# A recommendation tower on one core: the first tile's products ahead of its neighbour's layers, turned rows among the layers, and own places for the weights

## The chip, the core and the metric

The kernel runs on one core of a Trainium2 chip. The metric is the device time of one execution in microseconds, the median of several runs. Lower is better.

## What is computed

For each of 2048 samples, 27 identifiers pick one row of 128 numbers from each of 27 tables. The dot products of all pairs of these rows (351 of them) and 16 dense numbers go through three layers.

```python
e = jnp.stack([tbl_0[ids[:, 0]], ..., tbl_26[ids[:, 26]]], axis=1)
dot = jnp.einsum('bnd,bmd->bnm', e, e)
z = dot.reshape(-1, 27 * 27)[:, pairs]
h = jnp.concatenate([z, dense_ctx], axis=1)
h = jnp.maximum(h @ W_top1 + b_top1, 0.0)
h = jnp.maximum(h @ W_top2 + b_top2, 0.0)
y = h @ W_top3
```

W_top1 is 367 x 512, W_top2 is 512 x 256, W_top3 is 256 x 1, all in float32.

## The kernel before

The batch is cut into 8 tiles of 256 samples (two halves t of 128). The work of a tile is a chain of named steps, and one list, STEPS, sets in which order TensorE, ScalarE and VectorE go through them. Each engine walks the same list in its own instruction stream and waits on semaphores.

- U(m, n), `onehot_unit`: one of 10 small tables for tile m. VectorE compares the identifiers with the row numbers (`columns`, 8 or 10 compares of 125 x 256, L645, made two units ahead and three ahead in one stretch), TensorE multiplies the table by the result (16 or 20 matmuls, L410 and L412), ScalarE copies the bank out (L544). The ring of compared columns holds 24. The identifiers come by SP's DMA (`load_idsb`, L291) into 8 buffers.
- R(m, t, b), `turn_rows`: the rows of the other 17 tables. GpSimd issues 34 gathers per tile (L391) in nine batches, the last of them (m, 1, 3); TensorE turns a batch of four (L422); ScalarE copies it out (L552). A gather of the next tile waits until its buffer's rows were turned.
- D(m, t, q, half), `dots_half`: dot products, 32 small matmuls (L437, two records each in the trace), eight such steps per tile. VectorE copies the bank of q = 0 (L656) and ScalarE that of q = 1 (L565).
- Then SP alone (`products`, `pairs`): it waits for both copies, stores them to DRAM (two DMAs, L335 and L336), waits for the store, and loads them back as 15 pieces (L276) with the pairs on the partitions. Only behind these does it load more identifiers (`ids_upto`).
- Z(m): ScalarE and VectorE split the loaded numbers in a high and a low part (`pairs_high` L570, `pairs_low` L660).
- H(m, n) four times, G(m, n) twice, S(m): the layers, with three matmuls for each product (high by high, low by high, high by low; L466 to L468). An H reuses one of two banks, so H(m, 2) waits until VectorE took the low part of H(m, 0) (L686).

The last tile's numbers do not go through DRAM: after its products come T and P (`turn_dots` L452, `turn_pairs` L462), then its layers.

The weights are split in high and low parts, five parts in all (`weights_high` L538, `weights_low` L631), at the steps U(1, 5) to U(1, 9). SP loads them raw (`load_weights`): three at once when the tables are done, the fourth and fifth between later loads of identifiers, because the raw parts share three places and wait for an earlier part to be split. The last split must be done before H(0, 0) (`hidden1`).

In the list of before, a tile's ten U and nine R stand first, with Z(m-1) near their end, and then the layers of tile m-1 alternate with the products of tile m. For tile 0 the products alternate with the first five units of tile 1 ("E").

Of the kernel before, what the change touches and what calls it, by code (L numbers as in the profile page):

```python
# [10 lines left out]
def dlrm_tower(nc, dense_t, ids_p, ids_t, tables, w_top1, w_top2, b_top2, w_top3, out):  # L11
# [7 lines left out]
    fp32 = mybir.dt.float32  # L19
# [37 lines left out]
    NIDS = 8  # L57
# [5 lines left out]
    for c in range(1, NC + 1):  # L63
        a = 0
        while a < NF:
# [7 lines left out]
    H1C = H1 // P  # L73
# [7 lines left out]

    EARLY = 5
    PRO = ["U", "R", "U", "R", "U", "R", "U", "U", "R", "R", "U", "R", "U", "U", "R", "U", "R", "U", "R"]
    BODY = [("H", 0), ("D", 0, 0, 0), ("H", 1), "E", ("C",), ("D", 0, 0, 1), ("H", 2), "E", ("D", 0, 1, 0), ("H", 3), "E", ("D", 0, 1, 1),
            ("D", 1, 0, 0), ("G", 0), "E", ("D", 1, 0, 1), ("G", 1), "E", ("D", 1, 1, 0), ("S",), ("D", 1, 1, 1),
            "U", "R", "U", "R", "U", "R", "U", "R", "U", "R", "U", "U", "R", ("Z",), "U", "R", "U", "R", "U", "R"]

    def steps_of(order, m):

# [20 lines left out]
        return [x for x in steps if 0 <= x[1] < NM]  # L110

    STEPS = steps_of(PRO, -1)
    for mm in range(NM + 1):
        STEPS += steps_of([x for x in BODY if mm < NM or x[0] in "HGS"], mm)
    at = STEPS.index(("Z", NM - 1))
    STEPS[at:at + 1] = [("T", n) for n in range((NF + 3) // 4)] + [("P", c) for c in range(len(ZC))]
    STEPS = [x for x in STEPS if x not in (("C", 0), ("C", NM - 1))]

    USE = {x: n for n, x in enumerate(x for x in STEPS if x[0] in "UR")}

# [6 lines left out]
    with ctx:  # L127
        def sb(name, shape, dt):
            return ctx.enter_context(nc.sbuf_tensor(name, shape, dt))
# [13 lines left out]
        work = sb("work", [P, 3 * RAW], fp32)  # L143
        z_hi = sb("z_hi", [P, NZ, MACRO], f32r)
        z_lo = sb("z_lo", [P, NZ, MACRO], f32r)
        h1_hi = sb("h1_hi", [P, H1C, MACRO], f32r)
        h1_lo = sb("h1_lo", [P, H1C, MACRO], f32r)

        with nc.sbuf_tensor("before_weights", [P, 3 * RAW + MACRO * EARLY], fp32) as held:
# [4 lines left out]
        w2_hi = sb("w2_hi", [P, H1C, H2], f32r)  # L154
        w2_lo = sb("w2_lo", [P, H1C, H2], f32r)
        y = sb("y", [1, MACRO], fp32)
        stage = sb("stage", [P, 2, 2 * H2], fp32)
        w3 = sb("w3", [P, H2C], fp32)
        b2 = sb("b2", [P, H2C], fp32)

# [10 lines left out]
        gram = [nc.dram_tensor(f"gram{n}", [P, BB * G], fp32).ap() for n in range(2)]  # L171


        parts = [work[:, H2_AT:H2_AT + 2 * H2], stage[:, 0, :], stage[:, 1, :]]
        W_PARTS = [(parts[c][0:w, 0:H1], w1_hi[0:w, c, :], w1_lo[0:w, c, :], w_top1[c * P:c * P + w, :]) for c, (_, w) in enumerate(ZC)]
        W_PARTS += [(parts[c // 2], w2_hi[:, c:c + 2, :].rearrange("p c h -> p (c h)"), w2_lo[:, c:c + 2, :].rearrange("p c h -> p (c h)"),
                     w_top2[c * P:(c + 2) * P, :].rearrange("(c p) h -> p c h", p=P)) for c in range(0, H1C, 2)]
        NW = len(W_PARTS)

# [98 lines left out]
        @block.sync  # L278
        def _(sp):
            def load_ids(m0, m1, semaphore):  # L280
                sp.dma_start(ids_sb[:, T * m0:T * m1, :],
                             ids_p.rearrange("p (a f) -> p a f", f=NF)[:, T * m0:T * m1, :]).then_inc(semaphore, 16)

            def load_idsb(u):
                if u >= len(UNITS):
                    return
                m, n = UNITS[u]
                if u >= NIDS:

                    sp.wait_ge(onehot_full, FIRST[u - NIDS + 1])  # L290
                sp.dma_start(idsb[0:RP, u % NIDS, :],  # L291
                             ids_t[ON_PE[n]:ON_PE[n] + 1, MACRO * m:MACRO * (m + 1)].to_broadcast([RP, MACRO])
                             ).then_inc(idsb_in[u % NIDS], 16)

            def load_table(n):

                wait(sp, lo_done, n - NRAW + 1)
                if n >= 3:
                    sp.wait_ge(raw_in[(n - 3) % NRAW], 32 * ((n - 3) // NRAW + 1))
                src = tables[ON_PE[n]].rearrange("(p k) d -> p (k d)", k=KTS[n])  # L300
                for p0, p1 in ((0, RP // 16 * 16), (RP // 16 * 16, RP)):
                    sp.dma_start(raw[n % NRAW][p0:p1, 0:KTS[n] * D], src[p0:p1, :]).then_inc(raw_in[n % NRAW], 16)

            def ids_upto(u, sent=[0]):

                while sent[0] <= min(u, len(UNITS) - 1):
                    load_idsb(sent[0])
                    sent[0] += 1

            load_ids(0, 1, ids_in)  # L310
            ids_upto(0)
            for n in range(NO):
                load_table(n)

                ids_upto(UNIT[0, n + 1] if n + 1 < NO else UNIT[0, n] + NIDS)
                if n == NRAW - 1:
                    load_ids(1, NM, ids_rest_in)

            def load_weights(n):

                if n < 3:
                    sp.wait_ge(lo_done, NO)
                else:
                    sp.wait_ge(w_lo_done, n - 2)
                dst, _, _, src = W_PARTS[n]
                if len(src.shape) == 3:
                    dst = dst.rearrange("p (c h) -> p c h", c=2)
                sp.dma_start(dst, src).then_inc(w_raw_in[n], 16)

            def products(m):  # L330


                for q in range(NQ):
                    sp.wait_ge(dot_out[q], T * (m + 1))
                sp.dma_start(gram[m % 2][:, NC * G:BB * G], work[:, 0:NF * G]).then_inc(gram_in, 16)  # L335
                sp.dma_start(gram[m % 2][:, 0:NC * G], work[:, (NF - NC) * G:NF * G]).then_inc(gram_in, 16)  # L336

# [12 lines left out]

            def send(m):

                sp.wait_ge(h_out, (H2C + 1) * (m + 1))
                sp.dma_start(out.rearrange("(m r) o -> m o r", m=NM)[m], y[:, :]).then_inc(y_sent, 16)

            for n in range(3):
                load_weights(n)
            for m in range(NM - 1):
                products(m)
                pairs(m)  # L360
                if m > 0:
                    send(m - 1)
                for n in range(EARLY if m == 0 else 0, NO):
                    if m == 0 and 3 <= n - EARLY + 2 < NW:
                        load_weights(n - EARLY + 2)

                    ids_upto(UNIT[m + 1, n] + NIDS)
            dense(NM - 1)
            send(NM - 2)
            send(NM - 1)  # L370

            sp.wait_ge(y_sent, 16 * NM)
# [385 lines left out]
```

## Time and profile before

| | us |
|---|---|
| median of 3 runs | 394.51 |
| lowest, highest | 391.7, 396.56 |
| the profiled execution | 393.05 |
| its span in the trace | 391.2 |

The span runs from the first to the last instruction of the program; the execution has 1.85 us around it. A timeline row gives the start, the duration, the engine, the line and the operation, and in brackets how long the engine sat idle before it and who ended that. TensorE's matmuls overlap, so the pace of a step is read from the start of one step to the start of the next. SPq is SP's queue, which only waits and issues DMAs.

### The profile page before, as it was taken

What the parts mean: (1) busy time and instruction counts of PE and PEld (TensorE: products, weight loads), DVE (VectorE), ACT (ScalarE), POOL (GpSimd) and SP (SyncE); (2) the same over time, 40 slices, a digit from 0 to 9 for tenths busy, and PEclk for the clock granted to TensorE, in tenths of its full rate; (3) what the DMA queues carried; (4) which work ended last, traced back from release to release, by engine and by line L of the source; (5) the groups of instructions that cost most, each with busy time, mean ns of one, the idle gap of its engine ahead of it and who ended that gap; (6) DMA issues with size and microseconds to landing.
All of it is one profiled execution on the core that took longest, in us unless ns stands there. A gap on an engine that the chain in (4) does not pass through costs nothing.

```text
span 391.2 us, 14346 instructions
## 1 busy us (share of the span) xinstructions
PE 335.7 (86%) x6231; PEld 312.3 (80%) x6231; DVE 254.7 (65%) x758; ACT 186.0 (48%) x269; POOL 267.6 (68%) x279
## 2 busy tenths in 40 slices
PE   0777598875299999899999999999999999999976
PEld 0666597765287998799888998899889987999875
DVE  4478899705641949566783969396929593875241
ACT  2245662463313664256534663377337642665252
POOL 5777778777777777777777777777777777770000
PEclk9878699995879999999999999999999999999999
DMA  6978683367522657354643665266526662540000
GB/s 157 209 203 227 149 154 103 96 185 142 125 68 57 203 100 129 86 186 101 118 111 104 182 111 125 69 211 117 125 59 214 114 130 64 198 109 14 6 2 0
DMA packets 35559, 47.58 MB, mean 122 GB/s; under 512 B 16959, under 2 KB 27735, under 8 KB 35497
## 3 DMA queue, kind: packets, MB, share of 16 engines
q1 hardware_dynamic: 26249, 28.83, 25.0%
q0 software_dynamic: 8704, 17.84, 24.0%
q8 instruction: 49, 0.80, 0.9%
q14 instruction: 13, 0.11, 0.1%
q10 hardware_dynamic: 544, 0.00, 0.1%
HBM read 37.46 MB, written 9.18 MB: 119 GB/s over the span
## 4 chain that ended last, share of the span: by engine, by line
PE 47%; DMA 21%; DVE 19%; SPq 7%; issue 4%; ACT 2%; DVEq 0%
DVE onehot L645 16%; PE dot_ps L437 11%; PE turned L410 9%; PE turned L412 8%; PE h_ps L466 6%; DMA work<-in_tbl_dram 6%; DMA idsb<-in_ids_t_dram 5%; SPq L276 4%; PE h_ps L467 4%; DMA gram<-work 4%; PE h_ps L468 4%; DMA before_weights<-in_tbl_dram 4%; DMA work<-in_W_top_dram 3%; PE turned L422 2%; PE h_ps L509 2%
## 5 line engine op out<-in xcount | busy, mean ns | idle before, releaser
L391 POOL DMA_INDIRECT emb<-in_tbl_dram,ids_sb x272 | 266.9, 981 | 84.3 <-issue 80.8
L645 DVE TENSOR_SCALAR onehot<-idsb,rowid 125x256 fp32r<-125x256 int32 x656 | 202.9, 383 | 60.6 <-DMA idsb<-in_ids_t_dram 39.1
L410 PE MATMUL turned<-onehot,tab_hi 125*128 125x256 f32 x656 | 177.7, 306 | 26.8 <-DVE tab_lo L623 15.4
L412 PE MATMUL turned<-onehot,tab_lo 125*128 125x256 f32 x656 | 169.5, 292 | 0.0
L410 PEld LDWEIGHTS turned<-onehot,tab_hi 125*128 125x128 f32 x656 | 131.3, 200 | 31.6 <-issue 19.4
L412 PEld LDWEIGHTS turned<-onehot,tab_lo 125*128 125x128 f32 x656 | 131.7, 201 | 0.0
L552 ACT COPY emb_t<-turned 128x512 f32<-128x512 f32 x64 | 81.3, 1281 | 0.0
L544 ACT COPY emb_t<-turned 128x256 f32<-128x256 f32 x75 | 51.6, 688 | 58.8 <-PE turned L412 58.8
L437 PE MATMUL dot_ps<-emb_t 128*27 128x27 f32 x4096 | 57.4, 193 | 5.4 <-issue 4.3
L437 PEld LDWEIGHTS dot_ps<-emb_t 128*27 128x27 f32 x4096 | 47.4, 105 | 17.3 <-issue 6.5
L422 PE MATMUL turned<-ident,emb 128*128 128x128 f32 x272 | 42.2, 278 | 6.3 <-DMA emb<-in_tbl_dram,ids_sb 3.2
L466 PE MATMUL h_ps<-z_hi,w_hi 128*128 128x256 f32 (+1 forms) x96 | 30.7, 320 | 10.8 <-DVE w_lo L631 7.8
L422 PEld LDWEIGHTS turned<-ident,emb 128*128 128x128 f32 x272 | 31.9, 142 | 7.6 <-DMA emb<-in_tbl_dram,ids_sb 5.4
L589 ACT ACTIVATE h_hi<-h_ps 128x256 fp32r<-128x256 f32 x32 | 12.6, 392 | 44.2 <-PE h_ps L468 44.2
L656 DVE COPY work<-dot_ps 128x432 f32<-128x432 f32 x16 | 14.8, 925 | 28.6 <-PE dot_ps L437 28.6
L466 PEld LDWEIGHTS h_ps<-z_hi,w_hi 128*128 128x128 f32 (+1 forms) x96 | 18.6, 194 | 12.3 <-issue 8.0
L467 PE MATMUL h_ps<-z_lo,w_hi 128*128 128x256 f32 (+1 forms) x96 | 27.5, 287 | 0.0
L468 PE MATMUL h_ps<-z_hi,w_lo 128*128 128x256 f32 (+1 forms) x96 | 27.4, 285 | 0.0
L686 DVE SCALAR_TENSOR_TENSOR h_lo<-h_ps,h_hi 128x256 fp32r<-128x256 f32 x32 | 13.0, 417 | 15.9 <-ACT h_hi L589 13.1
L596 ACT ACTIVATE work<-h_ps,b 128x256 f32<-128x256 f32 x16 | 7.6, 475 | 31.1 <-PE h_ps L468 31.1
L466 PE MATMUL h_ps<-h_hi,w_hi 128*128 128x256 f32 x64 | 19.6, 307 | 0.9 <-DVE h_lo L686 0.9
L467 PEld LDWEIGHTS h_ps<-z_lo,w_hi 128*128 128x128 f32 (+1 forms) x96 | 18.8, 196 | 0.0
(51 smaller groups left out, 195.5 us busy)
## 6 DMA issues: line engine op xcount, KB each, us to landing
idsb<-in_ids_t_dram SPq DMA_DIRECT2D x80, 125.0 KB
gram<-work SPq DMA_DIRECT2D x7, 864.0 KB
emb<-in_tbl_dram,ids_sb POOLq DMA_INDIRECT x272
gram<-work SPq DMA_DIRECT2D x7, 416.0 KB
work<-in_tbl_dram SPq DMA_DIRECT2D x6, 448.0 KB
work<-gram SPq DMA_DIRECT2D x77, 27.0 KB
before_weights<-in_tbl_dram SPq DMA_DIRECT2D x3, 448.0 KB
before_weights<-in_tbl_dram SPq DMA_DIRECT2D x1, 560.0 KB
```

Source lines behind the costliest of these rows:

```text
L276: engine.dma_start(zt[p:p + n, k, :].rearrange("p (s g) -> p s g", s=S), gram_piece(m, piece)).then_inc(zt_in, 16)
L391: nc.gpsimd.indirect_dma_start(out=emb[:, tile, n, :], out_offset=None, in_=tables[f], in_offset=bass.IndirectOffsetOnAxis(ap=ids_sb[:, T ...
L410: nc.tensor.matmul(bank[:, 0:MACRO], tab_hi[0:RP, CHUNK0[n] + k, :], onehot[0:RP, c % RING, :], start=(k == 0), stop=False)
L412: nc.tensor.matmul(bank[:, 0:MACRO], tab_lo[0:RP, CHUNK0[n] + k, :], onehot[0:RP, c % RING, :], start=False, stop=(k == KTS[n] - 1)).then_ ...
L422: last = nc.tensor.transpose(turned[use % NTB][:, q * P:(q + 1) * P], emb[:, tile, n, :], ident[:, :])
L437: last = nc.tensor.matmul(dot_ps[q][ROW * s:ROW * s + NF, g * NF:(g + 1) * NF], one, one, start=True, stop=True)
L466: nc.tensor.matmul(bank, w_hi, x_hi, start=first, stop=False)
L467: nc.tensor.matmul(bank, w_hi, x_lo, start=False, stop=False)
L468: return nc.tensor.matmul(bank, w_lo, x_hi, start=False, stop=final)
L544: nc.scalar.copy(dst, turned[USE[("U", m, n)] % NTB][:, 0:MACRO]).then_inc(turned_out, 1)
L552: nc.scalar.copy(emb_t[:, t * P:(t + 1) * P, 4 * b:4 * b + 4].rearrange("d p f -> d f p"), turned[USE[("R", m, t, b)] % NTB][:, :].rearran ...
L645: nc.vector.tensor_scalar(onehot[0:RP, c % RING, :], idsb[0:RP, u % NIDS, :], rowid[KTS[n]][0:RP, k:k + 1], None, ALU.is_equal).then_inc(o ...
```

## The change

The list of steps is made anew, and the raw weights get places of their own.

- For tile 1, its first products D(1, 0, 0, *) stand ahead of tile 0's layers, directly behind the units and Z(0).
- In each tile from 1 on, R(m, 1, 1), R(m, 1, 2) and R(m, 1, 3) stand among the layers of tile m-1 and the products of tile m, and no longer between the units. D(m, 1, ...) comes behind G(m-1, 1).
- Z(1) to Z(6) stand behind the seventh unit of the next tile, one R earlier than before; Z(0) stands behind the tenth.
- All five raw weight parts are loaded in one go, the first into `work` as before and four into the place that h1 takes later. The five identifier loads for units 18 to 22 are issued ahead of the first store of products.

```diff
-    BODY = [("H", 0), ("D", 0, 0, 0), ("H", 1), "E", ("C",), ("D", 0, 0, 1), ("H", 2), "E", ("D", 0, 1, 0), ("H", 3), "E", ("D", 0, 1, 1),
-            ("D", 1, 0, 0), ("G", 0), "E", ("D", 1, 0, 1), ("G", 1), "E", ("D", 1, 1, 0), ("S",), ("D", 1, 1, 1),
-            "U", "R", "U", "R", "U", "R", "U", "R", "U", "R", "U", "U", "R", ("Z",), "U", "R", "U", "R", "U", "R"]
+    FIRST_D = [("D", 0, 0, 0), "E", ("D", 0, 0, 1), "E", ("D", 0, 1, 0), "E", ("D", 0, 1, 1), ("D", 1, 0, 0), "E", ("D", 1, 0, 1), "E",
+               ("D", 1, 1, 0), ("D", 1, 1, 1)]
+    UNITS_ROWS = ["U", "R", "U", "R", "U", "R", "U", "R", "U", "R", "U", "U", ("Z",), "U", "U", "R", "U"]
+    PRODUCTS = [("H", 0), ("D", 0, 0, 0), ("H", 1), ("D", 0, 0, 1), ("C",), ("R", 1, 1), ("H", 2), ("D", 0, 1, 0), ("H", 3), ("D", 0, 1, 1),
+                ("R", 1, 2), ("G", 0), ("R", 1, 3), ("G", 1), ("D", 1, 0, 0), ("D", 1, 0, 1), ("S",), ("D", 1, 1, 0), ("D", 1, 1, 1)]
+    UNITS_ROWS_0 = [x for x in UNITS_ROWS if x != ("Z",)] + [("Z",)]
+    PRODUCTS_1 = [("D", 0, 0, 0), ("D", 0, 0, 1), ("C",), ("R", 1, 1), ("H", 0), ("H", 1), ("D", 0, 1, 0), ("H", 2)] + PRODUCTS[8:]
...
-    for mm in range(NM + 1):
-        STEPS += steps_of([x for x in BODY if mm < NM or x[0] in "HGS"], mm)
...
+    STEPS += steps_of(FIRST_D, 0)
+    for mm in range(NM - 1):
+        STEPS += steps_of(UNITS_ROWS if mm else UNITS_ROWS_0, mm) + steps_of(PRODUCTS if mm else PRODUCTS_1, mm + 1)
...
+        with nc.sbuf_tensor("before_layers", [P, H1C * 2 * MACRO], fp32) as held:
+            raw_weights = [held[:, 2 * H2 * n:2 * H2 * (n + 1)] for n in range(H1C * MACRO // H2)]
...
-        parts = [work[:, H2_AT:H2_AT + 2 * H2], stage[:, 0, :], stage[:, 1, :]]
+        parts = [work[:, H2_AT:H2_AT + 2 * H2]] + raw_weights
...
-                if n < 3:
+                if n == 0:
+
                     sp.wait_ge(lo_done, NO)
-                else:
-                    sp.wait_ge(w_lo_done, n - 2)
...
-            for n in range(3):
+            for n in range(NW):
                 load_weights(n)
+
+            ids_upto(UNIT[1, EARLY - 1] + NIDS)
...
-                    if m == 0 and 3 <= n - EARLY + 2 < NW:
-                        load_weights(n - EARLY + 2)
```

The instructions at three places show how the lists come out; lines of the changed kernel are up to 9 higher for the same statement.

On SP, before, this stands behind the load of tile 0's pieces (work<-gram): six loads of identifiers (idsb), the fourth weight part, and the fifth.

```order
L276 DMA work<-gram 27x4x64 x3
L291 DMA idsb<-in_ids_t_dram 125x256 x6
L328 DMA work<-in_W_top_dram 128x2x256
L291 DMA idsb<-in_ids_t_dram 125x256
L328 DMA stage<-in_W_top_dram 128x2x256
L291 DMA idsb<-in_ids_t_dram 125x256 x3
```

In the changed kernel SP issues this, from the last table on: eight loads of identifiers, all five weight parts, five more loads of identifiers, and then the store of tile 0's products.

```order
L300 DMA idsb<-in_ids_t_dram 125x256 x8
L335 DMA work<-in_W_top_dram 128x512
L335 DMA before_layers<-in_W_top_dram 128x512
L335 DMA before_layers<-in_W_top_dram 112x512
L335 DMA before_layers<-in_W_top_dram 128x2x256 x2
L300 DMA idsb<-in_ids_t_dram 125x256 x5
L342 DMA gram<-work 128x1728
L343 DMA gram<-work 128x832
```

Two weight parts and the identifiers of unit 18 have moved from behind tile 0's store and loads to the front of them.

On ScalarE, before, this is the end of the units of tile 1 and the start of tile 0's layers (w1_hi and w2_hi are the weights' high parts, z_hi the pairs', h1_hi a layer's, emb_t the turned rows or units):

```order
L538 CAST w1_hi<-stage 112x512
L552 COPY emb_t<-turned1 128x4x128
L544 COPY emb_t<-turned2 128x256
L538 CAST w2_hi<-work 128x512
L552 COPY emb_t<-turned3 128x4x128
L544 COPY emb_t<-turned0 128x256
L538 CAST w2_hi<-stage 128x512
L552 COPY emb_t<-turned1 128x4x128
L589 ACTIVATE h1_hi<-h_ps0 128x256
```

and in the changed kernel:

```order
L545 CAST w2_hi<-before_layers 128x512
L559 COPY emb_t<-turned1 128x4x128
L551 COPY emb_t<-turned2 128x256
L545 CAST w2_hi<-before_layers 128x512
L577 CAST z_hi<-work 128x768
L559 COPY emb_t<-turned3 128x4x128
L596 ACTIVATE h1_hi<-h_ps0 128x256
L596 ACTIVATE h1_hi<-h_ps1 128x256
L596 ACTIVATE h1_hi<-h_ps0 128x256
L596 ACTIVATE h1_hi<-h_ps1 128x256
L572 COPY work<-dot_ps1 128x16x27
L559 COPY emb_t<-turned0 128x4x128
```

The pairs' split z_hi now stands behind the last weight part, and the copies of turned rows (128x4x128) that stood ahead of the layers' h1_hi stand behind them.

On TensorE, before, R(7, 1, 3), the last turned rows of all, stands ahead of H(6, 0):

```order
L410 MATMUL turned2<-onehot,tab_hi 128x256
L412 MATMUL turned2<-onehot,tab_lo 128x256
L422 MATMUL turned3<-ident,emb 128x128 x4
L466 MATMUL h_ps0<-z_hi,w1_hi 128x256
L467 MATMUL h_ps0<-z_lo,w1_hi 128x256
L468 MATMUL h_ps0<-z_hi,w1_lo 128x256
```

and in the changed kernel between the last matmuls of G(6, 0) and the first of G(6, 1):

```order
L473 MATMUL h_ps0<-h1_hi,w2_hi 128x256
L474 MATMUL h_ps0<-h1_lo,w2_hi 128x256
L475 MATMUL h_ps0<-h1_hi,w2_lo 128x256
L429 MATMUL turned3<-ident,emb 128x128 x4
L473 MATMUL h_ps1<-h1_hi,w2_hi 128x256
L474 MATMUL h_ps1<-h1_lo,w2_hi 128x256
L475 MATMUL h_ps1<-h1_hi,w2_lo 128x256
```

All of H(6, *), D(7, 0, ...) and G(6, 0) have moved ahead of the last turned rows; G(6, 1), D(7, 1, ...) and S(6) still follow.

## Rows read from the trace of the kernel before

**Rows 1.** The page: span and busy time of each engine.
```profile
span 391.2 us, 14346 instructions
PE 335.7 (86%) x6231; PEld 312.3 (80%) x6231; DVE 254.7 (65%) x758; ACT 186.0 (48%) x269; POOL 267.6 (68%) x279
```

**Rows 2.** SP's timeline: issue time, time taken, line, DMA, count.
```profile
87.20 4.31 SPq L291 DMA_DIRECT2D idsb<-in_ids_t_dram  x6
91.57 1.89 SPq L328 DMA_DIRECT2D work<-in_W_top_dram  x1
...
127.55 0.36 SPq L335 DMA_DIRECT2D gram<-work  x1
...
141.00 10.85 SPq L291 DMA_DIRECT2D idsb<-in_ids_t_dram  x10
...
334.96 0.35 SPq L335 DMA_DIRECT2D gram<-work  x1
```

**Rows 3.** PE's timeline: start, duration, line, operation, count [idle before, releaser].
```profile
92.51 0.55 PE L410 MATMUL turned<-onehot,tab_hi 125*128 125x256 f32 x1 [7.25 <-DVE onehot L645]
...
108.46 0.55 PE L466 MATMUL h_ps<-z_hi,w_hi 128*128 128x256 f32 x1 [7.78 <-DVE w_lo L631]
...
156.58 0.39 PE L466 MATMUL h_ps<-z_hi,w_hi 128*128 128x256 f32 x1 [0.47 <-DVE h_lo L686]
```

**Rows 4.** VectorE's timeline, first two tiles.
```profile
81.92 0.69 DVE L631 TENSOR_TENSOR w_lo<-work,w_hi 128x512 fp32r<-128x512 f32 x1 [3.43 <-ACT w_hi L538]
92.01 2.33 DVE L645 TENSOR_SCALAR onehot<-idsb,rowid 125x256 fp32r<-125x256 int32 x8 [9.40 <-DMA idsb<-in_ids_t_dram]
...
127.02 12.39 DVE L645 TENSOR_SCALAR onehot<-idsb,rowid 125x256 fp32r<-125x256 int32 x40 [3.77 <-PE turned L412]
144.76 2.60 DVE L645 TENSOR_SCALAR onehot<-idsb,rowid 125x256 fp32r<-125x256 int32 x8 [5.35 <-DMA idsb<-in_ids_t_dram]
...
148.15 8.05 DVE L645 TENSOR_SCALAR onehot<-idsb,rowid 125x256 fp32r<-125x256 int32 x26
```

**Rows 5.** ScalarE's timeline, tile 0's copied products and the fourth weight part.
```profile
88.67 0.83 ACT L570 CAST z_hi<-work 128x768 fp32r<-128x768 f32 x1 [3.94 <-DMA work<-gram]
...
103.85 0.62 ACT L538 CAST w_hi<-work 128x512 fp32r<-128x512 f32 x1 [6.89 <-DMA work<-in_W_top_dram]
```

**Rows 6.** GpSimd: the gathers in the groups by line (busy, mean ns | idle before).
```profile
L391 POOL DMA_INDIRECT emb<-in_tbl_dram,ids_sb x272 | 266.9, 981 | 84.3 <-issue 80.8
```

**Rows 7.** GpSimd's timeline: the last gather.
```profile
351.65 0.95 POOL L391 DMA_INDIRECT emb<-in_tbl_dram,ids_sb  x1 [0.30 <-issue]
```

**Rows 8.** Table by stretch: PE, PEld, DVE, ACT, POOL busy, PEclk, DMA share, GB/s.
```profile
354.00:355.00 1.00, 1.00 (x11) 1.00 (x10) 1.00 (x5) 0.79 (x2) 0.00 (x0) 1.00 0.11 16
355.00:356.00 1.00, 1.00 (x10) 1.00 (x9) 0.74 (x3) 0.96 (x1) 0.00 (x0) 1.00 0.00 0
...
108.00:111.00 3.00, 2.54 (x38) 2.35 (x41) 0.31 (x1) 0.24 (x1) 2.39 (x3) 0.50 0.30 92
...
127.00:139.40 12.40, 12.40 (x108) 12.40 (x107) 12.38 (x40) 8.71 (x11) 9.35 (x11) 1.00 0.57 181
```

**Rows 9.** PE's timeline of the last tile, from its last turned rows on.
```profile
356.84 0.60 PE L422 MATMUL turned<-ident,emb 128*128 128x128 f32 x4
357.20 0.36 PE L466 MATMUL h_ps<-z_hi,w_hi 128*128 128x256 f32 x1
...
364.24 1.20 PE L437 MATMUL dot_ps<-emb_t 128*27 128x27 f32 x112
366.10 0.31 PE L437 MATMUL dot_ps<-emb_t 128*27 128x27 f32 x16 [0.66 <-issue]
366.34 0.39 PE L466 MATMUL h_ps<-h_hi,w_hi 128*128 128x256 f32 x1
...
367.96 0.74 PE L437 MATMUL dot_ps<-emb_t 128*27 128x27 f32 x64
...
373.50 3.11 PE L452 MATMUL turned<-ident,work 128*64 128x128 f32 x27 [1.03 <-issue]
```

More of the change, by code:

```diff
@@ L112, in dlrm_tower @@
     STEPS = steps_of(PRO, -1)
-    for mm in range(NM + 1):
-        STEPS += steps_of([x for x in BODY if mm < NM or x[0] in "HGS"], mm)
-    at = STEPS.index(("Z", NM - 1))
-    STEPS[at:at + 1] = [("T", n) for n in range((NF + 3) // 4)] + [("P", c) for c in range(len(ZC))]
-    STEPS = [x for x in STEPS if x not in (("C", 0), ("C", NM - 1))]
+    STEPS += steps_of(FIRST_D, 0)
+    for mm in range(NM - 1):
+        STEPS += steps_of(UNITS_ROWS if mm else UNITS_ROWS_0, mm) + steps_of(PRODUCTS if mm else PRODUCTS_1, mm + 1)
+    STEPS += [("T", n) for n in range((NF + 3) // 4)] + [("P", c) for c in range(len(ZC))]
+    STEPS += steps_of([x for x in PRODUCTS if x[0] in "HGS"], NM)
     USE = {x: n for n, x in enumerate(x for x in STEPS if x[0] in "UR")}
@@ L156, in dlrm_tower @@
         y = sb("y", [1, MACRO], fp32)
-        stage = sb("stage", [P, 2, 2 * H2], fp32)
         w3 = sb("w3", [P, H2C], fp32)
@@ L171, in dlrm_tower @@
         gram = [nc.dram_tensor(f"gram{n}", [P, BB * G], fp32).ap() for n in range(2)]
-        parts = [work[:, H2_AT:H2_AT + 2 * H2], stage[:, 0, :], stage[:, 1, :]]
+        parts = [work[:, H2_AT:H2_AT + 2 * H2]] + raw_weights
         W_PARTS = [(parts[c][0:w, 0:H1], w1_hi[0:w, c, :], w1_lo[0:w, c, :], w_top1[c * P:c * P + w, :]) for c, (_, w) in enumerate(ZC)]
-        W_PARTS += [(parts[c // 2], w2_hi[:, c:c + 2, :].rearrange("p c h -> p (c h)"), w2_lo[:, c:c + 2, :].rearrange("p c h -> p (c h)"),
+        W_PARTS += [(parts[NZ + c // 2], w2_hi[:, c:c + 2, :].rearrange("p c h -> p (c h)"), w2_lo[:, c:c + 2, :].rearrange("p c h -> p (c h)"),
                      w_top2[c * P:(c + 2) * P, :].rearrange("(c p) h -> p c h", p=P)) for c in range(0, H1C, 2)]
```

## The prediction

> **What bounds the kernel now.** I read the page first, then the groups by line, the timelines of each engine, and the table by stretch. TensorE is busy for 335.7 of 391.2 us [rows 1], and from the second tile on it goes from step to step with waits of about half a microsecond, of which the last row of the group is one [rows 3]. A busy TensorE need not be the bound, so I looked for what the tiles wait for.
>
> The store of each tile's products marks its end on SP: 127.55 us for tile 1, 334.96 us for tile 6 [rows 2]. That is 207.4 us for five tiles, 41.5 us each. For the last tile the first turning of products, at 373.50 us [rows 9], is the mark, 38.5 us later. I call these marks M1 to M7; M1 to M7 is 245.95 us, and M7 to the end is 17.7 us.
>
> Three things compete.
> - GpSimd: 272 gathers take 266.9 us, and nearly all of the 84.3 us between them is issue, no wait for anyone [rows 6]. They run one after the other until 352.60 us [rows 7]. No order of steps makes them end earlier.
> - The loop over SP: mark, store, 15 loads, and identifiers only at 141.00 us [rows 2]. VectorE waits 5.35 us for these, until 144.76, and then makes compares without a break (8, the pairs' low part, 26) until 156.2 us [rows 4], where TensorE waits 0.47 us for a low part that stands behind them [rows 3].
> - TensorE's own work.
>
> Ahead of tile 1's mark there are two long waits: 7.25 us before 92.51 and 7.78 us before 108.46 us [rows 3]. The first ends with compares that waited 9.40 us for identifiers [rows 4], whose loads SP issued at 87.20 us, behind the store and the pieces [rows 2]. The second ends with a weight's low part. The fourth weight part was issued at 91.57 us [rows 2], and ScalarE idled 6.89 us until it was there, at 103.85 us [rows 5].
>
> **The first tile.** Both waits lose their cause, as the identifiers of units 18 to 22 and all weights are issued before the store. What is late next is VectorE. From its first weight part, at 81.92 us [rows 4] and unmoved, the changed kernel gives it five weight parts, the compares of units 18 to 21 (8 + 10 + 8 + 8) and the pairs' low part, ahead of H(0, 0). A compare costs 12.39 / 40 = 0.31 us, a weight part 0.69, the pairs about 0.85 (from 147.36 to 148.15, rounded up) [rows 4]: 34 x 0.31 + 5 x 0.69 + 0.85 = 14.8 us, so H(0, 0) starts at about 96.8 us and not at 108.46: 11.7 us earlier. The pairs themselves are there at 88.67 us [rows 5], so they don't decide. TensorE has D(1, 0, 0, *) and R(1, 1, 1) to do in the wait; by these it comes to a stop for some 4 to 5 us.
>
> From H(0, 0) to M1 before took 127.55 - 108.46 = 19.1 us. Two D steps leave this stretch (0.72 us each: 128 pieces from 364.24 to 366.34 without the wait of 0.66, halved [rows 9]) and two R enter (0.36 each, 356.84 to 357.20 [rows 9]): 18.4 us. So M1 comes at about 115.2 us, 12.3 us earlier. Bounds: 113 if TensorE's clock stays up, 119 if weights or identifiers land late. The new loads before the store share the DMA engines with the gathers; I give that nothing, as they are issued right behind the tables, long before 81.92 us, when the first of them is split.
>
> On the clock: after its wait of 7.78 us TensorE had a granted clock of 0.50 (1.2 GHz) from 108 to 111 us [rows 8]. The stretch of 19.1 us holds this slow start. The Trainium skill, "TensorE: Matmul & The Clock Gate", section on HAM oscillation, says that waits for data between bursts of matmuls send the clock back to half, so that each burst starts cold. By it the new wait before H(0, 0) costs the same slow start; with a clock that stays up, those 3 us at half speed would be 1.5 us shorter. I keep the slow start.
>
> **The loop, six times.** Three sets of turned rows, 0.36 us each, move from between the units to the layers. Between the units they cost nothing where TensorE waits for compares anyway; among the layers one of them fits in the 0.47 us wait for the low part. The new order also puts other work between a copied bank and its next use, which removes waits like the 0.66 us [rows 9]. Per loop that is between -0.5 and +0.8 us; I take +0.2, so +1 us for six. Z moves by one R on ScalarE and VectorE; the pairs' split keeps its place behind the same compares, so I give it nothing. M7 by this count: 115.2 + 245.95 + 1 = 362.2 us.
>
> **The last tile and the gathers.** Before, 16.66 us lie between the last turned rows and M7 (356.84 to 373.50). H(6, *), three D up to 364.24 us, the fourth D (0.72) and G(6, 0) (366.34 to 367.96) now lie ahead of them: 7.04 + 0.72 + 1.62 = 9.4 us [rows 9]. So M7 stands 7.3 us behind the last turned rows. These cannot start before the last gather has landed. It is issued until 352.60 us [rows 7], bytes still move in the slice from 354 and none in the next [rows 8], so 354.8 us is the gate. M7 by this count: 362.1 us.
>
> The two counts meet. As the later one decides, I take 362.5 us: 11.0 us less than 373.50. The rest of 17.7 us is unchanged. The span is 380.2 us, the execution 382.1 us with the 1.85 us around it. The profiled execution of 393.05 us lies 1.5 us under the median of the runs; with about half of that added I predict 383.0 us.
>
> Does GpSimd keep its pace? From 127 to 139.4 us VectorE was busy for 12.38 of 12.40 us, and GpSimd for 9.35 of them, 75% [rows 8]; over its whole run it is 266.9 of 351 us, 76% [rows 6]. The Trainium skill, "SBUF — State Buffer", section on the two separate sides, says that some VectorE instructions lock GpSimd out of a shared port for their whole length. By that rule more tightly packed compares would push the gate of 354.8 us back; these rows show no such effect, and I leave it where it is. Each R still comes more than 15 us before GpSimd needs its buffer: with M1 at 115 us, R(2, 0, 0) is done at about 117 us, and the gathers of tile 3 begin 170 gathers before the end, at 352.6 - 170 x 1.29 = 133 us (351 / 272 = 1.29 us each).
>
> **Rivals.**
> 1. The start gains and the loops give it back. For it: the moved rows could stand in the open in every loop (+0.8 us), and R(m, 1, 1) to R(m, 1, 3) can now hold up layers where a gather is late. If TensorE then idles and starts at 1.2 GHz as at 108 us, a loop costs 1 to 2 us more. Against it: TensorE stays behind GpSimd until the last tiles. Tile 2's gathers end at about 133 us by the count above, and its last turned rows come 7.3 us ahead of M2, at about 151 us. Price: 6 x 0.8 to 6 x 2, M7 at 367 to 374 us, the execution at 386.6 to 394 us. Likewise if the fourth weight part stays late.
> 2. The change doesn't do what it says in the first tile: VectorE still waits there for a weight part or identifiers, as five weight loads and five loads of identifiers now go out together. H(0, 0) at 104 us would put M7 at 369 us and the execution at 389 us.
> 3. Slower than before: the loop over SP grows. From the mark to the identifiers it is 13.45 us in tile 1 (127.55 to 141.00 [rows 2]). The loop is now the only thing that paces tiles 2 to 6, so a longer store or slower pieces go straight to the end. From 11 / 6 = 1.9 us more per loop on, all is lost; at 3.1 us the kernel is 2% slower, at 402 us. Against it: the bytes and their order within a loop are the same.
>
> **Chances.** Forecast, both counts within 4 us: 0.70. Rivals 1 and 2: 0.24. Rival 3: 0.06. A measurement of this kernel can tell about 2% from no change: 386.6 to 402.4 us. So faster 0.70, same 0.24, slower 0.06. The low end of the range is the gate with a fast run, 380 us; the high end takes in most of rivals 1 and 2, 390 us.
>
> **What would show it.** The last gather ends within 2 us of 352.6 us and the last turned rows start at 354.8 to 356 us. H(0, 0) starts near 97 us, with VectorE's pairs' low part as releaser. SP's store comes at about 115 us for tile 1 and 323 us for tile 6 (before 334.96 - 12.3 + 5 x 0.2). M7 follows the last turned rows by 7.3 us. I am wrong if TensorE waits in the first tile for a DMA, if a loop is over 1 us longer than before, or if the gathers wait for turned rows.

## The result and the profile after

The changed kernel takes 388.43 us (median of 5 runs, 388.14 to 390.55), the kernel before 395.23 us (5 runs beside it, 391.7 to 396.56). The ratio is 0.985, with an interval from 0.981 to 0.989: a gain of 1.5%, where 383.0 us was predicted. The profiled execution took 390.55 us, its span is 388.7 us. Some executions of these kernels are disturbed and some per cent longer; all ratios leave them out, and where the profile of an experiment fell in one, only the places of its waits are used.

The page of the kernel after: the span and the busy times, which answer to [rows 1], and the queue that brings one engine's instructions (packets, MB, share).

```profile
span 388.7 us, 14346 instructions
PE 336.7 (87%) x6231; PEld 310.5 (80%) x6231; DVE 255.7 (66%) x758; ACT 188.3 (48%) x269; POOL 267.1 (69%) x279
...
q8 instruction: 49, 0.80, 0.9%
```

Every engine does the same work as before, in 2.5 us less. The third line matters below. The timelines of TensorE, SP and GpSimd after answer to [rows 2, 3, 7, 9].

```profile
96.21 0.58 PE L473 MATMUL h_ps<-z_hi,w_hi 128*128 128x256 f32 x1 [3.69 <-DVE z_lo L667]
...
113.61 0.25 PE L444 MATMUL dot_ps<-emb_t 128*27 128x27 f32 x6 [1.26 <-issue]
...
156.34 0.36 PE L444 MATMUL dot_ps<-emb_t 128*27 128x27 f32 x23 [1.44 <-issue]
...
361.55 0.60 PE L429 MATMUL turned<-ident,emb 128*128 128x128 f32 x4
...
363.51 1.24 PE L444 MATMUL dot_ps<-emb_t 128*27 128x27 f32 x126
...
367.20 1.10 PE L444 MATMUL dot_ps<-emb_t 128*27 128x27 f32 x108 [1.45 <-issue]
369.33 1.03 PE L459 MATMUL turned<-ident,work 128*64 128x128 f32 x4 [1.03 <-issue]
```

```profile
114.92 0.35 SPq L342 DMA_DIRECT2D gram<-work  x1
...
157.81 0.35 SPq L342 DMA_DIRECT2D gram<-work  x1
...
329.22 0.35 SPq L342 DMA_DIRECT2D gram<-work  x1
```

```profile
351.13 0.95 POOL L398 DMA_INDIRECT emb<-in_tbl_dram,ids_sb  x1 [0.30 <-issue]
```

H(0, 0) starts at 96.21 us (predicted 96.8) and M1 is 114.92 us (115.2). The last gather is issued until 352.08 us, as before. But M7, the turning of products, comes at 369.33 us, not at 362.5. From M1 to M7 the kernel takes 254.4 us instead of 245.95: 8.5 us longer, where +1 was predicted. The last turned rows, at 361.55 us, wait for nobody, 9.5 us after the last gather was issued. So the loops gave back most of the 12.6 us that the first tile had gained.

Where the loops lost it, the view of TensorE's waits shows, between M1 and M7, first of the kernel after and then of before. The columns are the total in us, the number, and the longest.

```profile
PE dot_ps L444 <- issue: 7.0, 9, 1.4
PE turned L417 <- DVE onehot L652: 4.1, 5, 1.9
PE turned L417 <- ACT emb_t L551: 1.8, 6, 0.3
PE h_ps L473 <- DVE h_lo L693: 1.5, 3, 0.6
PE turned L459 <- issue: 1.0, 1, 1.0
PE turned L429 <- issue: 0.6, 1, 0.6
```

```profile
PE h_ps L466 <- DVE h_lo L686: 2.5, 5, 0.7
PE dot_ps L437 <- issue: 2.2, 5, 0.8
PE turned L410 <- ACT emb_t L544: 1.1, 4, 0.3
PE turned L452 <- issue: 1.0, 1, 1.0
PE turned L410 <- DVE onehot L645: 1.0, 2, 0.5
PE h_ps L467 <- issue: 0.8, 1, 0.8
```

"issue" is idle time that no semaphore explains. It grew from 4.0 to 8.6 us (+4.6). The waits for compares grew by 3.1 us, those for the copied bank by 0.7, and the waits of the layers fell by 1.0. That is +7.4 of the +8.5 us.

Waits are not all of it: a step that is paced by another engine also runs longer without a wait long enough for this view. So I also added up the time of each kind of step, from the start of a matmul to the start of the next, with the idle time put to the step that waited. The columns on the right are experiments below (of experiment 6 the second run); the 1.0 us before the first T is left out.

| M1 to M7, us | before | changed | exp. 1 | exp. 2 | exp. 4 | exp. 6 |
|---|---|---|---|---|---|---|
| U | 126.9 | 132.6 | 129.4 | 127.5 | 129.1 | 122.5 |
| R | 19.5 | 21.8 | 22.4 | 28.6 | 25.8 | 26.3 |
| D | 42.4 | 46.1 | 41.1 | 46.1 | 43.5 | 48.1 |
| H, G, S | 56.1 | 52.9 | 54.8 | 54.3 | 54.0 | 51.1 |
| M1 to M7 | 245.95 | 254.4 | 248.7 | 257.4 | 253.4 | 249.0 |

With the change the U steps lost 5.7 us, the D steps 3.7 and the R 2.4; the layers gained 3.2. So there are two losses to explain: the issue waits of the D steps, and the longer U and R.

**What the issue waits are.** I numbered TensorE's records in the order of their starts (12,462 weight loads and matmuls, and 189 of its sequencer, nearly all semaphores), and looked up where the issue waits stand, and when a transfer of queue q8 landed before them. Worked out from the records of four runs (D2100 is D(2, 1, 0, 0); "shifted" and "close" are experiments 3 and 5 below):

```
kernel     step       number   mod 256  transfer landed  wait ended  wait, us
before     D2100        4033       193           160.06      161.56      0.77
before     D7100       11969       193           364.68      366.10      0.66
after      D1111        3009       193           112.14      113.61      1.26
after      D2111        4545       193           155.04      156.34      1.44
after      D7110       12225       193           365.76      367.20      1.45
shifted    D1110        3009       193           114.74      116.22      0.61
shifted    D2110        4545       193           155.86      157.28      1.14
close      D2011        4034       194           155.69      157.21      1.47
close      D2101        4289       193           159.93      161.30      2.32
```

In the 13 profiles of this study there are 117 issue waits of over 0.2 us at number 193 or 194 of a block of 256 (from 60 us on). Elsewhere there are the 1.03 us of the first T, which are the same before and after (in experiment 3 the view names ScalarE's copy of the products, L574, as what ended them), and one wait of 0.27 us. Each of the 117 ends 1.2 to 1.8 us after one of the transfers of q8 has landed. The 49 transfers carry 0.80 MB / 49 = 16 KB each, and TensorE's 12,651 records are 49.4 times 256. So TensorE's instructions come in blocks of 256, and it stops where one isn't there. They come no further ahead than one block: if the transfers are put to the places 193 in their order, none of them, in any of the 13 traces, starts more than 34 records ahead of the place before its own, and no place is passed sooner than 1.19 us after its transfer has landed. TensorE seldom catches up with the transfers: the matmuls of a U take about 0.12 us each. But the row at 363.51 us shows 126 matmuls of D in 1.24 us; with their weight loads that is a block. Before, an H, a G or S stood between most D steps. Now D(m, 1, 0, 0), D(m, 1, 0, 1), S, D(m, 1, 1, 0) and D(m, 1, 1, 1) follow each other at the end of each tile, two blocks in some 3.3 us (in tile 7 from 363.51 to 368.30 us, less the wait), and there the waits stand (D1111, D2111, D3111, D4111, D5110, D6110, D7110: 0.4 to 1.45 us each, 7.6 us in all). The Trainium skill, "Runtime: NRT & Kernel Launch", section on instruction fetch mechanics, states that instructions are fetched in 16 KiB blocks of 256 and that crossing a block is mostly hidden. The trace agrees with the size; in a row of small matmuls the crossing isn't hidden here.

### The profile page after: what moved, and what is told of

It reads as the page before. It is cut to its first block, busy times and chain, and to the rows that moved or that the text cites. A ratio compares the mean times of both kernels' runs of the same rounds, so it can differ in the third digit from the quotient of the medians.

```text
span 388.7 us, 14346 instructions
## 1 busy us (share of the span) xinstructions
PE 336.7 (87%) x6231; PEld 310.5 (80%) x6231; DVE 255.7 (66%) x758; ACT 188.3 (48%) x269; POOL 267.1 (69%) x279
## 3 DMA queue, kind: packets, MB, share of 16 engines
q1 hardware_dynamic: 26249, 28.83, 24.9%
## 4 chain that ended last, share of the span: by engine, by line
PE 53%; DVE 12%; DMA 11%; POOL 9%; issue 8%; SPq 4%; ACT 3%; DVEq 0%; POOLq 0%
PE dot_ps L444 11%; PE turned L417 11%; DVE onehot L652 9%; PE turned L419 9%; POOL emb L398 9%; PE h_ps L473 6%; DMA idsb<-in_ids_t_dram 5%; DMA gram<-work 5%; PE h_ps L474 4%; PE h_ps L475 4%; PE turned L429 4%; SPq L285 4%; PE h_ps L516 2%; DMA emb<-in_tbl_dram,ids_sb 2%; PE turned L459 1%
## 5 line engine op out<-in xcount | busy, mean ns | idle before, releaser
L417 PEld LDWEIGHTS turned<-onehot,tab_hi 125*128 125x128 f32 x656 | 130.2, 198 | 24.0 <-issue 16.9
L559 ACT COPY emb_t<-turned 128x512 f32<-128x512 f32 x64 | 80.2, 1264 | 10.4 <-PE turned L429 10.4
L444 PE MATMUL dot_ps<-emb_t 128*27 128x27 f32 x4096 | 55.5, 193 | 11.5 <-issue 9.4
L444 PEld LDWEIGHTS dot_ps<-emb_t 128*27 128x27 f32 x4096 | 46.0, 104 | 22.8 <-issue 13.1
L429 PE MATMUL turned<-ident,emb 128*128 128x128 f32 x272 | 43.4, 282 | 11.8 <-DMA emb<-in_tbl_dram,ids_sb 10.8
L429 PEld LDWEIGHTS turned<-ident,emb 128*128 128x128 f32 x272 | 31.0, 142 | 14.7 <-DMA emb<-in_tbl_dram,ids_sb 12.6
L572 ACT COPY work<-dot_ps 128x432 f32<-128x432 f32 x16 | 15.0, 939 | 21.3 <-PE dot_ps L444 21.3
L473 PE MATMUL h_ps<-h_hi,w_hi 128*128 128x256 f32 x64 | 19.4, 302 | 0.9 <-DVE h_lo L693 0.9
```

The costliest lines, as they stand in the source:

```text
L417: nc.tensor.matmul(bank[:, 0:MACRO], tab_hi[0:RP, CHUNK0[n] + k, :], onehot[0:RP, c % RING, :], start=(k == 0), stop=False)
L429: last = nc.tensor.transpose(turned[use % NTB][:, q * P:(q + 1) * P], emb[:, tile, n, :], ident[:, :])
L444: last = nc.tensor.matmul(dot_ps[q][ROW * s:ROW * s + NF, g * NF:(g + 1) * NF], one, one, start=True, stop=True)
L473: nc.tensor.matmul(bank, w_hi, x_hi, start=first, stop=False)
L559: nc.scalar.copy(emb_t[:, t * P:(t + 1) * P, 4 * b:4 * b + 4].rearrange("d p f -> d f p"), turned[USE[("R", m, t, b)] % NTB][:, :].rearran ...
```

## Experiments

Two theories were tested; they don't exclude each other. **A:** the close D steps run out of instructions. **B:** the turned rows that moved among the layers stand in the open and cost the time. Each run has a run of the kernel before beside it on its chip, to which its ratio goes.

**1. Alternate again.** The changed kernel, but the products of a tile alternate with the layers as before.

```diff
-    PRODUCTS = [("H", 0), ("D", 0, 0, 0), ("H", 1), ("D", 0, 0, 1), ("C",), ("R", 1, 1), ("H", 2), ("D", 0, 1, 0), ("H", 3), ("D", 0, 1, 1),
-                ("R", 1, 2), ("G", 0), ("R", 1, 3), ("G", 1), ("D", 1, 0, 0), ("D", 1, 0, 1), ("S",), ("D", 1, 1, 0), ("D", 1, 1, 1)]
+    PRODUCTS = [("H", 0), ("D", 0, 0, 0), ("H", 1), ("D", 0, 0, 1), ("C",), ("R", 1, 1), ("H", 2), ("D", 0, 1, 0), ("R", 1, 2), ("R", 1, 3),
+                ("H", 3), ("D", 0, 1, 1), ("D", 1, 0, 0), ("G", 0), ("D", 1, 0, 1), ("G", 1), ("D", 1, 1, 0), ("S",), ("D", 1, 1, 1)]
```

> The changed kernel, but in the products' stretch D(m, 1, ...) alternates with G and S again, as in the kernel before, with R(m, 1, 2) and R(m, 1, 3) directly ahead of H(m-1, 3). Theory A (instruction blocks): TensorE's waits that the trace puts down to issue come where 256 instructions of its stream go by too fast, four D steps in a row; from M1 on they are 7.7 us in the changed kernel and 2.7 us in the one before. With D alternating they fall to about 3 us, M1 to M7 from 254.4 to about 250 us, and the time from 388.4 to about 384 us. Theory B (the turned rows in the open): the R stay among the layers, so M1 to M7 stays at 254 us and the time at 388 us, within 1 us.

385.01 us (4 runs), ratio 0.980 (0.974 to 0.985). M1 is 115.53 us and M7 364.24 us: 248.7 us between them, 5.7 less than with the change. TensorE's waits from 115.5 to 364.3 us:

```profile
PE dot_ps L444 <- issue: 1.6, 5, 0.7
PE turned L417 <- DVE onehot L652: 1.5, 1, 1.5
PE turned L459 <- issue: 1.0, 1, 1.0
PE turned L429 <- issue: 0.6, 1, 0.6
```

The issue waits of the products fell from 7.0 to 1.6 us, and the D steps by 5.0 us, as A says. The moved rows are still among the layers, so B doesn't explain this. The U steps took 3.2 us less too, which A doesn't say; why stays open. And the U and R steps are still 5.4 us longer than before.

**2. The rows back between the units**, in tiles 2 to 6.

```diff
+    UNITS_ALL_ROWS = ["U", "R", "U", "R", "U", "R", "U", "R", "U", "R", "U", "U", "R", ("Z",), "U", "R", "U", "R", "U", "R"]
+    PRODUCTS_NO_ROWS = [x for x in PRODUCTS if x[0] != "R"]
...
-        STEPS += steps_of(UNITS_ROWS if mm else UNITS_ROWS_0, mm) + steps_of(PRODUCTS if mm else PRODUCTS_1, mm + 1)
+        late = mm in (0, NM - 2)
+        STEPS += steps_of((UNITS_ROWS if mm else UNITS_ROWS_0) if late else UNITS_ALL_ROWS, mm)
+        STEPS += steps_of((PRODUCTS if mm else PRODUCTS_1) if late else PRODUCTS_NO_ROWS, mm + 1)
```

> The changed kernel, but in tiles 2 to 6 R(m, 1, 1) to R(m, 1, 3) stand between the units as before; tiles 1 and 7 as changed. Theory B (the turned rows in the open): two R of 0.36 us per loop no longer stand behind the compares, five loops: 3.6 us less, M1 to M7 about 250.8 us and the time about 385 us. Theory A (instruction blocks): without the R the eight D steps lie closer together, the waits for issue stay or grow (7 to 9 us from M1 on), and the time stays at 388 to 389 us.

392.31 us (10 runs), ratio 0.994 (0.9905 to 0.9975): slower than the change, not faster. The waits of TensorE, from 113 to 370 us (up to M7, at 373.28 us, the second row is 7.6 us):

```profile
PE turned L434 <- DMA emb<-in_tbl_dram,ids_sb: 8.2, 5, 2.4
PE dot_ps L449 <- issue: 6.0, 7, 1.6
```

The first row is new. With the first tile done earlier, the rows come before their gathers have landed; the moved rows had covered that. This cover I had not seen in the change. So neither forecast of the time came true, and B is not refuted: the U steps fell by 5.1 us, of the kind that B forecast, and the R, by their waits for gathers, took 6.7 us more. The D steps stayed at 46.1 us, as A says.

**3. The blocks shifted.** 64 more transposes of the identity at the start (128 records), to no use, so that each step stands half a block further on.

```diff
+            for _ in range(64):
+                nc.tensor.transpose(turned[0][:, 0:P], ident[:, :], ident[:, :])
```

> The changed kernel with 64 more transposes of the identity at the start of TensorE's stream, 128 instructions, while it waits for the first table; their result is overwritten. Theory A (instruction blocks): the waits for issue still lie at the same place of a block of 256 instructions, so they fall on other steps than in the changed kernel (128 instructions are one D step), and their sum may change by 2 us either way. Rival (the wait belongs to the step, to its bank or a semaphore): the same D steps wait as in the changed kernel (D(1,1,1,1), D(2,1,1,1), D(3,1,1,1), D(4,1,1,1), D(5,1,1,0), D(7,1,1,0)), and the time is the same.

Five of 11 executions took 385.4 to 389.4 us, ratio 0.984 (0.979 to 0.988), the others 391.2 to 397.0 us: no clear change in the time. But the waits went elsewhere: from D(m, 1, 1, 1) to D(m, 1, 1, 0) in tiles 1 to 4, and from D(m, 1, 1, 0) to D(m, 1, 1, 1) in 5 to 7, always to number 193 or 194 of a block (table above). So the wait belongs to a place in TensorE's stream, not to a step, a bank or a copy.

**4. The loads alone.** The order of before, with the weights' own places and the early loads of identifiers.

> The kernel before with the weights' own places and the early identifiers alone; the list of steps is that of before. Theory (gathers as gate): H(0, 0) comes some 8 to 12 us earlier, but the last turned rows cannot start before the last gather has landed, 354.4 us, and 16.7 us lie from there to M7: M7 at 371 us, the execution at 389 to 391 us, 1% under before. Rival (the order is not needed): M7 comes as much earlier as H(0, 0), and the execution is at 381 to 385 us.

394.11 us (10 runs), ratio 0.998 (0.994 to 1.002): no gain at all, against what I expected. GpSimd's and TensorE's timelines in the first tile:

```profile
88.74 0.94 POOL L388 DMA_INDIRECT emb<-in_tbl_dram,ids_sb  x1 [0.30 <-issue]
```

```profile
96.23 1.11 PE L419 MATMUL turned<-ident,emb 128*128 128x128 f32 x4 [6.04 <-DMA emb<-in_tbl_dram,ids_sb]
...
103.61 0.36 PE L463 MATMUL h_ps<-z_hi,w_hi 128*128 128x256 f32 x1 [1.36 <-DVE w_lo L628]
```

R(1, 1, 2) stands ahead of H(0, 0) there. The last of its gathers is issued until 89.68 us; the turning that waits for it starts 6.5 us later. R(1, 1, 3) follows, and the layers start at 103.61 us and not at 96. That is still 4.9 us earlier than before, and M1, at 121.42 us, is 6.1 us earlier. But the loops give it all back: M1 to M7 is 253.4 us, 7.5 us more than before, 6.3 of it in the R. The waits of TensorE from 60 to 375 us, 8.0 us of them ahead of H(0, 0), show for what:

```profile
PE turned L419 <- DMA emb<-in_tbl_dram,ids_sb: 14.1, 7, 6.0
```

So the early loads gain only if the rows move behind the layers. Whether the order gains without the early loads, no run shows.

**5. All products close.** In tiles 2 to 7 all eight D steps stand behind the layers.

```diff
+    PRODUCTS_CLOSE = [("H", 0), ("H", 1), ("C",), ("R", 1, 1), ("H", 2), ("R", 1, 2), ("H", 3), ("R", 1, 3), ("G", 0), ("G", 1),
+                      ("D", 0, 0, 0), ("D", 0, 0, 1), ("D", 0, 1, 0), ("D", 0, 1, 1), ("D", 1, 0, 0), ("D", 1, 0, 1), ("S",),
+                      ("D", 1, 1, 0), ("D", 1, 1, 1)]
...
-        STEPS += steps_of(UNITS_ROWS if mm else UNITS_ROWS_0, mm) + steps_of(PRODUCTS if mm else PRODUCTS_1, mm + 1)
+        STEPS += steps_of(UNITS_ROWS if mm else UNITS_ROWS_0, mm) + steps_of(PRODUCTS_CLOSE if mm else PRODUCTS_1, mm + 1)
```

> The changed kernel, but in tiles 2 to 7 all layers of the tile before and the turned rows stand first and the eight D steps behind them, broken only by S. The work is the same. Theory A (instruction blocks): eight D steps are 4 blocks of 256 instructions, each used up in 1.3 us; if a block takes about 3.5 us to come, three or four waits of 1.5 to 2.5 us come per tile, 6 us per tile where the changed kernel has 1.3: M1 to M7 grows by 25 to 30 us and the time to 410 to 418 us. Rival (the order of the D steps is not what costs): within 3 us of the changed kernel, 386 to 391 us.

425.1 us (4 runs), ratio 1.079 (1.074 to 1.084): beyond what was expected. TensorE's waits from 113 to 406 us, and two of them in its timeline:

```profile
PE dot_ps L448 <- issue: 24.9, 15, 2.3
PE h_ps L477 <- DVE h_lo L697: 12.8, 9, 2.2
```

```profile
157.21 1.78 PE L448 MATMUL dot_ps<-emb_t 128*27 128x27 f32 x127 [1.47 <-issue]
161.30 0.43 PE L448 MATMUL dot_ps<-emb_t 128*27 128x27 f32 x18 [2.32 <-issue]
```

The issue waits of the products are 24.9 us, against 7.0 and the 1.26 before M1, so 8.3 us, with the change. The layers, with no products between them, wait 12.8 us for low parts: the alternation paid for both. From M1 to M7 this run is 35.7 us longer than the change; 24.9 us of it are idle time. The other 10.8 us lie in the steps themselves, at a granted clock of 0.92 from 113 to 405 us, against 1.00 from M1 to M7 of the change. From one release to the next in a row of D steps it is 161.30 - 157.21 = 4.1 us, elsewhere in this run down to 3.6: that is the price of a block, against the 1.24 us of the D steps when the instructions are there. In these rows the next transfer starts 1.1 to 1.8 us after the wait before it has ended, takes 0.9 to 1.0 us, and the next wait ends 1.3 to 1.5 us after it has landed.

**6. Identifiers ahead of the store.** The other loss is in the U steps; the 4.1 us that TensorE waits there for compares end with identifiers behind SP's loop. The changed kernel, with three more loads of identifiers ahead of each tile's store; run twice.

```diff
+                if m > 0:
+                    ids_upto(UNIT[m, NO - 1] + NIDS + 3)
```

> The changed kernel, but SP issues the identifiers of the next three units (28 to 30 of 10 per tile and so on) ahead of each store of products and not behind it. Theory A (instruction blocks are what the loop lost): only the wait of the ninth unit for identifiers goes, 4.1 us in all in the changed kernel's tiles 2 to 6, and VectorE starts it earlier; the issue waits stay: 382 to 386 us. Rival C (the loop over SP carries the loss of 8.5 us): M1 to M7 falls by 8 us or more, 378 to 381 us.

> The changed kernel with the identifiers ahead, repeated beside the run before it on the same chip and for a profile: 381 to 384 us, ratio 0.968 to 0.976, issue waits 7 to 9 us and waits for gathers 9 to 11 us between 113 us and the first turning of products, none for compares.

382.49 us, ratio 0.972 (0.967 to 0.976), and 383.21 us, 0.967 (0.962 to 0.972): 5 to 6 us better than the change. M7 is 363.57 us in the second. Its waits of TensorE from 113 to 370 us hold none for compares; those for gathers take their place, fewer than the 9 to 11 us expected, and the issue waits stay:

```profile
PE dot_ps L446 <- issue: 8.6, 8, 1.7
PE turned L431 <- DMA emb<-in_tbl_dram,ids_sb: 6.2, 4, 2.2
```

All in all TensorE idles about as long as with the change (16.6 against 16.9 us from M1 to M7). The gain is in the U steps: 10.1 us less, 5.9 of them idle time and 4.2 of them pace, time that counted as busy while TensorE went behind the compares. The R take 4.5 us of it back, the D 2.0.

**7. Both: alternate, identifiers ahead**; run three times.

> The kernel of e1_alternate with the identifiers of e6_ids_ahead. Both theories: faster than either alone where the last gather is not yet the end: it is issued until 349 to 352 us and lands 2 us later, and M7 stands 10 us behind the last turned rows here, so M7 is not before 361 us and the time is not under 379 us: 379 to 383 us.

> The same kernel as the run before (products alternating with the layers, ids of the next tile ahead of its products), for an interval. By the theory of instruction blocks and late gathers it keeps both gains: 379 to 383 us, ratio to before 0.96 to 0.97, and faster than each of the two edits alone (385.0 and 382.5 us). If the two gains were one and the same (both only move where TensorE waits), it would stand at 382 to 385 us, ratio 0.97 to 0.98.

> The alternating order with the identifiers ahead, a third time, beside the two others on the same chip: 380 to 384 us, ratio 0.965 to 0.975, waits for gathers 10 to 12 us, issue waits 2 to 4 us. If a gather's wait takes the place of an issue wait one for one, this run and the one before it differ by less than 1 us.

First 379.1 and 382.65 us in two of four executions (387.4 and 387.8 in the others), too few for an interval; then 383.94 us, 0.974 (0.9675 to 0.981); then 382.4 us, 0.9645 (0.959 to 0.970). No better than experiment 6, so the two gains are not additive, against the second expectation. In the second of these runs the issue waits of the products are down to 0.9 us, and TensorE waits for gathers instead:

```profile
PE turned L431 <- DMA emb<-in_tbl_dram,ids_sb: 12.1, 8, 2.6
...
PE dot_ps L446 <- issue: 0.9, 3, 0.4
```

Two of these waits, with the last gather of the batch (GpSimd) and the turning that waits (TensorE):

```profile
135.12 0.94 POOL L400 DMA_INDIRECT emb<-in_tbl_dram,ids_sb  x1 [0.30 <-issue]
...
349.54 0.94 POOL L400 DMA_INDIRECT emb<-in_tbl_dram,ids_sb  x1 [0.30 <-issue]
```

```profile
141.78 0.66 PE L431 MATMUL turned<-ident,emb 128*128 128x128 f32 x4 [2.62 <-DMA emb<-in_tbl_dram,ids_sb]
...
352.09 0.66 PE L431 MATMUL turned<-ident,emb 128*128 128x128 f32 x4 [1.00 <-DMA emb<-in_tbl_dram,ids_sb]
```

The gather gate that I had put at the end of the program now acts in most tiles: 5.7 us from the issue's end to the turning in tile 2, 1.6 us in the last.

**8. The version between.** Identifiers ahead; the rows later than in the alternating order, and at most two D steps in a row.

```diff
+    PRODUCTS = [("H", 0), ("D", 0, 0, 0), ("H", 1), ("D", 0, 0, 1), ("C",), ("R", 1, 1), ("H", 2), ("D", 0, 1, 0), ("R", 1, 2), ("H", 3),
+                ("D", 0, 1, 1), ("R", 1, 3), ("G", 0), ("D", 1, 0, 0), ("D", 1, 0, 1), ("G", 1), ("D", 1, 1, 0), ("S",), ("D", 1, 1, 1)]
...
```

> Identifiers ahead as in the two runs before this one, and an order between the changed kernel's and the alternating one: the turned rows R(m, 1, 2) and R(m, 1, 3) come later than in the alternating order, so that the gathers have more time to land, and at most two D steps stand in a row, so that TensorE does not use up its instructions. By the theory that late gathers and instruction blocks each cost time: waits for gathers fall from 12.1 us to 5 to 9 us, issue waits stay at 2 to 4 us, the first turning of products comes about 7.5 us behind R(7, 1, 3), which stands at 352 to 353 us; execution 379 to 381 us, ratio 0.96 to 0.967. If the last gather alone sets the time and the rest is noise, it stands with the two others at 382 to 384 us, 0.972 to 0.975.

381.62 us (6 runs, 379.74 to 383.16), ratio 0.963 (0.958 to 0.968): just above the 379 to 381 us expected.

```profile
PE dot_ps L446 <- issue: 4.2, 7, 1.5
PE turned L431 <- DMA emb<-in_tbl_dram,ids_sb: 4.0, 3, 2.0
```

The waits for gathers fell to 4.0 us, lower than expected, the issue waits of the products are 4.2 us, just above, and the last turned rows wait for none. It has the lowest median on its chip, 6.8 us under the change's, but its interval overlaps those of experiments 6 and 7 (0.967 and 0.9645 beside it). That it is better than before is certain; that it is the best of the three is not.

## Why the prediction was wrong

- **The first tile: right.** H(0, 0) at 96.2 us (96.8), released by the pairs' low part as said, after a wait of 3.69 us (4 to 5). M1 at 114.9 us (115.2). The identifiers of all five units 18 to 22 (not of unit 18 alone) went out ahead of tile 0's store, from 54.67 to 67.04 us. The slow start that I kept is there: behind the wait the granted clock is 0.53, close to the lower level of 1.2 GHz, and in the next stretch 0.90. The Trainium skill, "TensorE: Matmul & The Clock Gate", section on HAM oscillation, has bursts behind waits for data start cold; the trace agrees, with these 0.53. The view by stretch (us, busy times of PE, PEld, DVE, ACT, POOL, granted clock, DMA share, GB/s):

```profile
96.00:99.00 3.00, 2.79 (x13) 2.79 (x14) 3.00 (x10) 0.38 (x1) 2.08 (x4) 0.53 0.31 96
99.00:102.00 3.00, 2.98 (x79) 2.71 (x79) 1.00 (x3) 0.39 (x1) 2.39 (x3) 0.90 0.24 64
```

- **The loop: the step that failed.** "Per loop that is between -0.5 and +0.8 us; I take +0.2, so +1 us for six." Measured: +8.5 us, 1.4 per loop. Two parts of that working failed. The first is the order of the D steps. The working gave a gain for other work "between a copied bank and its next use, which removes waits like the 0.66 us". That wait was none for a bank: it is number 11969 of TensorE's stream, a missing block of instructions, as the table shows. So the reading was wrong in kind, and the sign with it: closer D steps make more such waits (+4.6 us), and experiments 1, 3 and 5 show it. The page of the profile, with its "issue", had said that no semaphore ends it. The second is the move of the rows, in the next point.
- **"Between the units they cost nothing": right there, mis-sized in their new place.** Without the rows between them, the U steps take 5.7 us more, 3.1 of it in longer waits for compares, and the R themselves 2.4 us more; the layers take 3.2 us less. Even with all of that gain put to the rows, they cost 0.8 us per loop, the upper bound of the range and not the 0.2 taken; the 3.7 us of the D steps are the other 0.6. Experiment 2 takes the loss of the U steps away again, and experiment 6 more than that by earlier identifiers. What the rows gain in their new place I had not counted at all: with them back in tiles 2 to 6 they wait 8.2 us for gathers, and the time is 392.3 us (experiment 2).
- **The gate: right as a place, without effect.** The last gather ended at 352.08 us (352.60), so GpSimd kept its pace here too. But TensorE came 6.7 us later than the gate of 354.8 us. The figure of about 2 us for a landing holds for the last gather of all (1.6 us in experiment 7); in the loops it was more, 5.7 us in experiment 7 and 6.5 us in experiment 4, which the loops feel once they are faster.
- **The last tile.** 7.78 us from the last turned rows to M7 (7.3), with an issue wait of 1.45 us inside; the wait of 1.03 us before T was in the 7.3 too. Without the 1.45 us it would be 6.3, so it is in part luck that it comes so near.
- **The rest.** 19.4 us from M7 to the end instead of 17.7. The same view by stretch:

```profile
366.00:368.00 2.00, 0.80 (x96) 0.80 (x98) 0.00 (x0) 0.23 (x1) 0.00 (x0) 1.00 0.00 1
368.00:371.00 3.00, 1.97 (x43) 1.61 (x31) 0.66 (x5) 0.88 (x1) 0.00 (x0) 0.71 0.03 5
371.00:374.00 3.00, 3.00 (x20) 2.51 (x18) 1.25 (x12) 1.38 (x14) 0.00 (x0) 0.72 0.00 0
```

TensorE was busy for 0.80 of 2 us around that wait, and then the granted clock was 0.71 and 0.72, so in part at the lower level, for six microseconds; in experiment 1, without the wait, it was 1.00 and the rest took 17.8 us. That is one execution each; the other runs of the change are about 2 us shorter than the profiled one, so it may not happen in each.
- **The rivals.** The first one came true, in its result (386.6 to 394 us) and in part by what it named, the rows in the open; the missing blocks of instructions none of them named. Rival 2 didn't happen. Of rival 3 the loop over SP did grow, but mostly TensorE's part of it: from the mark to the identifiers the six loops take 72.5 us, 70.9 before.

Open: why a wait ends only 1.2 to 1.8 us after the transfer has landed, and how much of the 5.7 us of the U steps comes from the moved rows and how much from later identifiers. No run separates these.

## What to carry to other kernels

Before closing up steps of many small matmuls, count TensorE's records: two steps of 128 here used a block of 256 instructions in 1.24 us, while a new one came every 3.6 to 4.1 us at best, so steps with few long matmuls belong between them. Add up the time by kind of step, from start to start, beside the waits: an engine that follows another closely counts as busy (4.2 us of the gain of experiment 6). An idle time that the profile puts down to "issue" has no releaser; number the engine's instructions and see whether its places repeat before you give it a cause. When an early stage is made faster, price the next gate (here gathers that land late) in every loop, not only at the end.

## What was not expected of the hardware

- TensorE stops at number 193 or 194 of each 256 records if the next block isn't there: 7.6 us of waits between M1 and M7 in the changed kernel, 24.9 us of the products in experiment 5. The transfer of a block starts at most 34 records ahead of the place of the block before (13 traces).
- Turned rows could start 1.6 us after the issue of the last gather of all, but 5.7 and 6.5 us after that of gathers in the loops (experiments 7 and 4).
